# The transpose of h per chunk: VectorE squares stored to DRAM and loaded back, in place of TensorE transposes

### Which function is being tuned?

```python
h = relu(layernorm(x));  x = x + relu(adj @ (h @ W) + b)      # layer 0, N = 4096, 128 features
h = relu(layernorm(x))                                        # layer 1 starts here
node_support = (adj - diag) @ h
edge_output  = gru_cell(node_support, h, edge weights)
for i in range(3):                                            # three attention heads
    hW = h @ gat_W[i]
    e  = leaky_relu(projections of sign(adj) @ hW)            # one number per node
    att = softmax over the edges of e
    edge_support += att * adj @ hW
node_output  = gru_cell(edge_support / 3, h, node weights)
x = x + de * edge_output + dn * node_output                   # de, dn: the diagonal of adj
```

### Which lines change?

VectorE transposes h right after the pieces for the first projection sums. Its transpose works on squares of 32x32, so the result has the four 32-row blocks of each tile in the wrong places. The squares lie in space that is free at that time (`wsum`, `sup0`, part of S). Twelve stores write them to DRAM, each square group to its place, and at tile 13 of each chunk four loads bring the chunk's h transposed into `hTc`. The TensorE transposes and the ScalarE copies go. VectorE waits for all stores before the window weights, ScalarE before its first copy of the support.

```diff
+TURNS = ((6, 7), (7, 8), (0, 6))
...
+        hT_dram = nc.dram_tensor("hT_scratch", (P // BLOCK, P, NC, P), F32)
...
+        squares = [place.rearrange("p (b c x) -> p b c x", b=P // BLOCK, x=P) for place in
+                   (wsum[:, :, :].rearrange("p t c -> p (t c)")[:, 0:CH], sup0, S[:, 2 * QT:NT, :].rearrange("p t j -> p (t j)"))]
...
+            def store_squares():
+                for i, (first, end) in enumerate(TURNS):
+                    sp.wait_ge(h_turned, sum(b - a for a, b in TURNS[:i + 1]))
+                    for b in range(P // BLOCK):
+                        sp.dma_start(hT_dram[:, b * BLOCK:(b + 1) * BLOCK, first:end, :], squares[i][:, b, :, :]).then_inc(h_stored, 16)
+
             for G in range(RING1, before_w + RING1):
+                if G - RING1 == (FILL_Z + FILL_U) // GRP1:
+                    store_squares()
                 sp.wait_ge(s_used, G - RING1 + 1)
                 load_s(G)
...
+                if it == 13:
+                    if c >= 2:
+                        sp.wait_ge(diff_ready, 2 * c - 2)
+                    for a in range(P // BLOCK):
+                        sp.dma_start(hTc[c % 2].rearrange("d (q a j) -> d q a j", q=QT, j=BLOCK)[:, :, a, :],
+                                     hT_dram[a, :, c, :].rearrange("d (q j) -> d q j", q=QT)).then_inc(hT_in, 16)
...
-                if it == 15:
-                    transpose_h(c)
                 if it == edge_at(c):
                     if c > 0:
                         pe.wait_ge(ot_ready, c)
-                    pe.wait_ge(hT_ready, c + 1)
+                    pe.wait_ge(hT_in, (c + 1) * (P // BLOCK) * 16)
                     hidden(0, c)
...
             def take_support(c):
                 act.wait_ge(sup_done, c + 1)
+                if c == 0:
+                    act.wait_ge(h_stored, len(TURNS) * (P // BLOCK) * 16)
...
-                if it == 20:
-                    take_hT(c)
...
+            def turn_h():
+
+                for to, (first, end) in zip(squares, TURNS):
+                    for c in range(first, end):
+                        nc.vector.transpose(to[:, :, c - first, :].rearrange("p b (q j) -> p b q j", j=BLOCK),
+                                            h[:, c * QT:(c + 1) * QT, :].rearrange("p q (b j) -> p b q j", j=BLOCK)).then_inc(h_turned, 1)
+
+            turn_h()
...
+                dve.wait_ge(h_stored, len(TURNS) * (P // BLOCK) * 16)
                 window_weights(0, pos, arg_ready, exp_ready, w_pos_ready)
```

More of the change, by code:

```diff
@@ L325, in build @@
         h_ready = sem("h_ready")
-        hT_done = sem("hT_done")
-        hT_ready = sem("hT_ready")
+        h_turned, h_stored, hT_in = sem("h_turned"), sem("h_stored"), sem("hT_in")
         u_ready = sem("u_ready")
@@ L683, in inputs @@
                 nc.tensor.matmul(bank[IN_N][:, :], wih[:, cell, 2, :], given, start=True, stop=True).then_inc(ni_done, 1)
[L685 to L692, removed]
             def turn_y(e):
@@ L954, in take_es @@
                 nc.scalar.copy(es, bank[IN_N][:, :]).then_inc(es_ready, 1)
[L956 to L960, removed]
             def store_out(e):
```

### What does the profiler show before the change?

The page is one execution under the profiler, slowest core; times in us unless marked ns, Lnnn a source line. Parts: engine busy times, 40 slices in busy tenths (PEclk is TensorE's granted clock), DMA queues, the critical chain, the costliest instruction groups (busy, mean ns, idle before and its releaser), DMA issues.

```text
span 1290.0 us, 11651 instructions
## 1 busy us (share of the span) xinstructions
PE 1275.7 (99%) x3774; PEld 575.9 (45%) x3774; DVE 1043.9 (81%) x1660; ACT 688.5 (53%) x1015; POOL 63.6 (5%) x58
## 2 busy tenths in 40 slices
PE   8999999999999999999999999999999999999998
PEld 5444444444444444444444444444444444444444
DVE  7466666752796979898989889798979897997997
ACT  6656565200464646555655556465556464564653
POOL 0000000000000100000000000001000001000100
PEclk9999999999999999999999999999999999999999
DMA  9888889946636335333633443354326334534100
GB/s 304 305 306 305 306 294 315 304 152 242 220 139 229 114 139 163 131 137 109 219 138 115 161 172 115 139 163 146 124 105 216 124 133 142 185 114 148 65 17 10
DMA packets 65366, 224.59 MB, mean 174 GB/s; under 512 B 6480, under 2 KB 16144, under 8 KB 57104
## 3 DMA queue, kind: packets, MB, share of 16 engines
q1 hardware_dynamic: 59360, 218.73, 48.8%
q10 hardware_dynamic: 5936, 5.03, 1.3%
HBM read 219.44 MB, written 4.29 MB: 173 GB/s over the span
## 4 chain that ended last, share of the span: by engine, by line
PE 89%; DVE 6%; DMA 2%; issue 1%; ACT 1%; ACTq 0%; DVEq 0%; POOL 0%; POOLq 0%; PEldq 0%
PE bank L646 47%; PE bank L550 16%; PE bank L576 13%; PE bank L634 3%; PE bank L670 3%; DVE big L1390 2%; DVE big L1382 2%; PE bank L681 2%; PE bank L676 1%; DMA ring<-in_adjT 1%; PE bank L683 1%; PE bank L558 1%; PE bank L538 1%; ACT big L937 0%; DMA big<-guard_scratch 0%
## 5 line engine op out<-in xcount | busy, mean ns | idle before, releaser
L646 PE MATMUL bank<-big,h 128*128 128x512 f32 x1536 | 694.8, 593 | 3.8 <-DVE big L1390 2.7
L937 ACT ACTIVATE big<-big,vecs 128x512 f32<-128x512 f32 x768 | 499.3, 713 | 301.0 <-DVE big L1382 250.3
L1390 DVE TENSOR_TENSOR big<-big 128x1536 f32<-128x1536 f32 x256 | 447.7, 1749 | 14.3 <-ACT big L937 14.3
L646 PEld LDWEIGHTS bank<-big,h 128*128 128x128 f32 x1536 | 289.8, 190 | 376.7 <-issue 354.3
L1382 DVE TENSOR_SCALAR big<-big,caps 128x512 f32<-128x512 f32 x768 | 357.4, 519 | 9.2 <-ACTq L929 8.7
L576 PE MATMUL bank<-ring,h 128*128 128x512 f32 x484 | 239.2, 593 | 0.9 <-ACT sup L888 0.9
L550 PE MATMUL bank<-ring,S 128*128 128x512 f32 x512 | 222.0, 593 | 2.4 <-DMA ring<-in_adjT 2.4
L821 ACT ACTIVATE big<-ring 128x1024 fp8e4<-128x1024 f32 x128 | 131.3, 1053 | 49.6 <-DMA ring<-in_adjT 47.7
L550 PEld LDWEIGHTS bank<-ring,S 128*128 128x128 f32 x512 | 96.3, 190 | 121.6 <-issue 113.6
L576 PEld LDWEIGHTS bank<-ring,h 128*128 128x128 f32 x484 | 90.5, 190 | 109.7 <-issue 109.7
L945 ACT ACTIVATE S<-bank,small 128x512 f32<-128x512 f32 x30 | 19.0, 683 | 121.8 <-PE bank L681 121.8
(11 more groups left out here) (178 smaller groups left out, 421.5 us busy)
## 6 DMA issues: line engine op xcount, KB each, us to landing
ring<-in_adjT SPq DMA_DIRECT2D x249, 512.0 KB, 4.9
big<-in_adjT SPq DMA_DIRECT2D x64, 1024.0 KB, 4.6
big<-rden_scratch SPq DMA_DIRECT2D x8, 768.0 KB, 11.3
big<-guard_scratch SPq DMA_DIRECT2D x7, 768.0 KB, 8.3
big<-in_adjT SPq DMA_DIRECT2D x7, 512.0 KB, 6.4
x_scratch<-work ACTq DMA_DIRECT2D x8, 256.0 KB, 5.3
big<-x_scratch SPq DMA_DIRECT2D x8, 256.0 KB, 4.1
out<-big ACTq DMA_DIRECT2D x7, 256.0 KB, 5.2
```

The source lines that it names most:

```text
L646: last = nc.tensor.matmul(bank[k][:, :], h[:, it, :], wgt[:, T % RING, k, :], start=(it == 0), stop=(it == NT - 1))
L937: nc.scalar.activation(expo[:, T % 2, k, :], args[:, T % 2, k, :], ACT.Exp, bias=scores[:, it, k:k + 1]).then_inc(e_ready, 1)
L1390: nc.vector.tensor_tensor(wgt[:, T % RING, :, :], expo[:, T % 2, :, :], edges[:, None, :].to_broadcast([P, HEADS, CH]), ALU.mult).then_inc ...
```

### How fast was the old version?

| what | value |
| --- | --- |
| time, median of 3 (lowest to highest) | 1290.59 us (1289.66 to 1292.03) |
| profiled execution: its time, its span | 1291.86 us, 1290.0 us |
| TensorE busy | 1275.7 us (99%) |
| VectorE busy | 1043.9 us (81%) |
| ScalarE busy | 688.5 us (53%) |
| GpSimd busy | 63.6 us (5%) |
| granted TensorE clock | 9 tenths or more in every slice |
| DMA | 65366 packets, 224.59 MB, mean 174 GB/s |
| packets under 512 B | 6480 |

### What happened to the run time?

The kernel needs nearly the same time, 0.36% more.

The kernel with the change takes 1295.74 us (median of 6, 1294.98 to 1296.18), beside 1291.53 us (median of 6) for the kernel before on the same chip. The ratio is 1.0036, with a 95% interval of 1.0024 to 1.0047: by the medians it is 4.2 us slower.

A forecast was written before the change was run, and what follows sets the result against it. TensorE was taken to bound the head stage, at 99% of the span. From 1290.6 us, 3.1 us came off and 0.1 us was added where VectorE binds sooner, giving 1287.6 us, range 1286.4 to 1291.0.

The forecast's parts named there:

- the time of the stores to DRAM: Ahead of the heads: 2 MB in twelve stores, starting near 262.71 to 268.5 us, in DRAM by about 278 us.
- The row that I sized them by: Profile row for DMA to DRAM: a store of 256 KB lands in 5.3 us.
- The rival: Stores land near 287 us, holding up window weights, projection products and first guard by 5 us: 1292.5 us; slower end 0.10.
- The gain in the heads: Head stage: 32 transposes off TensorE, seven of eight groups on the path at 0.44 us each, 3.1 us.
- the group of chunk 2: At about 629 us: its 0.44 us is lost, as the chain runs on VectorE until 634.11 us.
- What was said to be free: Eight VectorE squares, 5.8 us, fit a 6.7 us gap before the heads; chunk loads land within some 24 us.
- The loads of 128-byte pieces: In the heads, 256 KB per chunk lands between issue and use, some 24 us, even at twice 11.3 us.

### Why was the prediction wrong?

I forecast 1287.6 us and a gain of 3 us. Measured were 1295.74 us, 4.2 us slower than the kernel before.

- **The step that failed is the time of the stores to DRAM.** The prediction said that, since a store of 256 KB lands in 5.3 us and the queues are nearly idle, the 2 MB in twelve stores "should be in DRAM by about 278 us". They landed at 288.4 us. The main cause of the outcome is that each of these stores ran on only four of the sixteen DMA engines. Its slowest dimension in DRAM is 4, the blocks of 32 rows. While hardly anything but stores was in the queues, from 264 to 278 us, the DMA share was 0.24 to 0.32 and the rate 69 to 104 GB/s. The row that I sized them by is a plain store of 128 partitions x 2 KB, with a slowest dimension of 128 on both sides; its duration could not be carried over to another shape.
- **What shows it:** the same twelve stores cut so that their slowest dimension is 32 on both sides kept 0.92 to 1.01 of the DMA engines busy at 203 to 261 GB/s, ended before 276 us, and the kernel took 1287.06 us, 8.7 us less than the change as it was (8.1 us by the ratios to the kernel before) and 3.3 us less than the kernel before. Cut so that it is 2, the share was 0.13 and the kernel took 1315.21 us. The Trainium skill, "DMA: Bandwidth & Descriptors", in its section on why a DMA increments its semaphore by 16, says that the slowest dimension that is not 1 is taken on both sides, and that the largest number up to 16 that divides both is the number of engines. By that rule the change gives 4 and the two other cuts 16 and 2; the measured shares agree.
- **What the late stores cost.** TensorE waited 6.7 us in the second support fill in place of 0.9 us: 5.8 us. While it stood still, its granted clock fell from 1.00 to 0.50, and the next 12 products took 8.05 us in place of 5.39 us: 2.7 us. Together that is 8.5 us, beside the 8.1 to 8.7 us by which the kernel with the well cut stores is faster.
- **The rival named the right place.** The strongest way to end slower was said to be stores that land near 287 us, which gives 5 us and 1292.5 us. They landed at 288.4 us. It named the window weights, the projection products and the first guard as what would be held up; what TensorE waited for was ScalarE's copy of the support. It had left out the fall of the clock, 2.7 us, and the forecast gave a slower end a chance of only 0.10. Nothing in the sum had looked at how the stores are shaped.
- **The gain in the heads was right.** It was put at 3.1 us. With TensorE's transposes put back on top of the well cut stores the kernel took 3.47 us more, which alone does not tell seven groups (3.0 us) from eight (3.4 us). The traces do: the group of chunk 2, which the prediction left out because the chain of waits ran on VectorE there, counts as well. The lag of the kernel with the change behind the kernel before falls from 6.24 to 5.80 us across just this group, while VectorE's operation that the chain names, ending at 634.1 us before, ends at 640.3 us after, 0.36 us after the products that it was said to release had begun at 639.98 us. So VectorE did not hold TensorE there: the operation that the chain picked had ended at the right moment by chance.
- **What was said to be free was free:** the eight VectorE transposes ran from 261.72 to 266.57 us, 4.9 us (0.67 us each, 0.70 us the first, each beginning shortly before the one ahead of it ended), where 5.8 us was forecast, and fitted the gap with 1.99 us to spare. The loads of 128-byte pieces, 64 KB each, landed in 5.3 us (median), and TensorE never waited for them.

### What carries over to other kernels?

Size a DMA by its shape as well as its bytes: look at the slowest dimension on each side, and when a stretch shows a DMA share near 4/16 or 2/16 while one transfer is all that moves, cut the transfer along another dimension before moving waits about. Moving the wait does not help while the slow transfer sits in the queue that the next loads use: with the wait for the large stores moved away, the kernel took 1295.16 us, and TensorE waited 6.2 us for its next loads instead. A stop of TensorE of some microseconds costs more than the stop where the clock falls behind it (here 2.7 us on top of 5.8 us), so price a late transfer with the products that run slow after it.

### What did the runs show of the hardware?

- On few engines the stores of 3072-byte pieces moved about 26 GB/s for each DMA engine in use: 52 GB/s at a share of 0.13 (two engines) and 104 GB/s at 0.26 (four). On all engines it was 203 to 261 GB/s at a share of 0.92 to 1.01, about 13 to 18 GB/s for each engine's worth of share, so four times the engines gave two to two and a half times the rate. The pieces are the same (512 packets of 3072 bytes in each trace), but each store of the wide cut reads 32 partitions, where the others read 128 and 64; what limits the wide one was not tried.
- Issuing was held up too. The eight large half stores on two engines took SyncE 19.61 us. The four large stores took 4.96 us in the change, but also 4.20 us cut for all engines, so about 1 us for each of them does not come from the few engines. The small stores ahead of them took 0.5 to 0.7 us each.
- TensorE stopped at 282.5 us. Its granted clock was 1.00 until 286 us and 0.50 from 288 us, and it stayed at 0.50 until 294 us although the products had resumed at 289.16 us. The Trainium skill, "TensorE: Matmul & The Clock Gate", in its part on the HAM clock gate, says that the low level is the default and that activity releases it. This trace agrees: the clock was low after idle time, and rose again only in 294 to 296 us (mean 0.87), with the products under way since 289.16 us.
